# Experts stage: seven norm chunks of the next block moved into the block ahead, with a wider rstd chain

**Profile.** One profiled execution on the slowest core, in us unless ns is written; L12 is line 12 of the kernel. 1 busy time (PEld: TensorE's weight loads), 2 busy tenths in 40 slices (PEclk: granted clock), 3 DMA queues, 4 the chain that ended last, 5 costly groups with the idle time before them and its releaser, 6 DMA issues. The chain is left out here.

```text
span 3964.0 us, 76958 instructions
## 1 busy us (share of the span) xinstructions
PE 3057.7 (77%) x21582; PEld 2017.1 (51%) x21582; DVE 3133.3 (79%) x6959; ACT 2605.7 (66%) x6555; POOL 2946.3 (74%) x3110
## 2 busy tenths in 40 slices
PE   6999966777777777777776488788877878888888
PEld 3666655666666666666665243344333333444333
DVE  4777757999999999999999277777777777777778
ACT  2556646777777777777777366666666666666666
POOL 1333455999999999999999677677777766776776
PEclk8999985555555555555555688989899989989889
DMA  3678684555555555555552421323122221323211
GB/s 151 195 224 234 190 235 122 154 151 152 150 154 149 154 151 151 150 152 150 152 153 82 159 102 65 118 69 116 65 83 98 70 105 65 120 71 111 70 37 38
DMA packets 710303, 507.13 MB, mean 128 GB/s; under 512 B 374869, under 2 KB 671925, under 8 KB 704694
## 3 DMA queue, kind: packets, MB, share of 16 engines
q1 hardware_dynamic: 709814, 501.50, 42.1%
HBM read 312.17 MB, written 188.77 MB: 126 GB/s over the span
## 5 line engine op out<-in xcount | busy, mean ns | idle before, releaser
L1516 ACT ACTIVATE part<-pair,gate 128x128 f32<-128x128 f32 x2304 | 656.9, 371 | 465.1 <-PE pair L1411 258.7
L958 POOL TENSOR_TENSOR rstd<-var,mhalf 96x8 f32<-96x8 f32 x384 | 806.8, 2101 | 64.0 <-DVE var L1131 46.6
L1005 PE MATMUL pair<-t_w,shared 55*96 55x96 f32 x8192 | 812.8, 386 | 52.7 <-ACT sv L1055 31.6
L1005 PEld LDWEIGHTS pair<-t_w,shared 55*96 55x96 f32 x8192 | 745.4, 268 | 128.2 <-ACT sv L1055 98.0
L1590 POOL TENSOR_TENSOR part<-part 128x256 f32<-128x256 f32 x576 | 418.8, 727 | 434.4 <-ACT part L1516 434.0
L1063 ACT ACTIVATE y_t<-y_t,rstd 96x128 f32<-96x128 f32 x1536 | 507.1, 404 | 354.4 <-POOL rstd L958 354.2
L1014 PE MATMUL bank<-ident,y_t 96*128 96x96 f32 x1536 | 350.9, 382 | 418.0 <-POOL y_t L967 417.3
L1731 DVE SCALAR_TENSOR_TENSOR fin<-pair,gate,fin 128x128 f32<-128x128 f32 x1728 | 606.3, 351 | 62.1
L1119 DVE TENSOR_TENSOR y_t<-sv,y_t 96x768 f32<-96x768 f32 x512 | 497.7, 999 | 116.4 <-ACT sv L1055 115.1
L1411 PE MATMUL pair<-ew_hi,tok_hi 128*128 128x512 f16 x1152 | 473.9, 411 | 144.3 <-DVE fin L1731 102.3
L1126 DVE BATCH_NORM_STATS2 stats<-y_t 96x6 f32<-96x256 f32 x1536 | 534.1, 404 | 0.0
(11 more groups left out here) (250 smaller groups left out, 6199.8 us busy)
## 6 DMA issues: line engine op xcount, KB each, us to landing
shared<-v_tokens SPq DMA_DIRECT2D x768, 96.0 KB
shared<-u_tokens SPq DMA_DIRECT2D x384, 192.0 KB, 2.6
v_tokens<-o_v SPq DMA_DIRECT2D x192, 192.0 KB, 2.5
u_tokens<-o_u SPq DMA_DIRECT2D x192, 192.0 KB, 2.9
z_cols<-zt SPq DMA_DIRECT2D x192, 192.0 KB, 2.8
z_rows<-zt SPq DMA_DIRECT2D x192, 192.0 KB, 2.7
zc<-z_cols SPq DMA_DIRECT2D x8, 4608.0 KB, 14.0
zr<-z_rows SPq DMA_DIRECT2D x64, 576.0 KB, 3.8
```

The lines of the kernel that those rows point to most:

```text
L958: nc.gpsimd.tensor_tensor(rstd[0:LINE, n % 3, :, :], var[0:LINE, n % 3, :, :], mhalf[0:LINE, 0:1].unsqueeze(2).to_broadcast([LINE, CH, 2]) ...
L1005: mm = nc.tensor.matmul(out[:, :, c, :], v_t[VR * r:VR * r + VK, k % 2, o, :, c], t_w[VR * r:VR * r + VK, o * CB + c, :].rearrange("p (m d ...
L1516: last = nc.scalar.activation(part[:, t % PR, e, :], pair[1][:, t % 2, e * C:(e + 1) * C], ACT.Copy, scale=gate[:, p, t, 4 + e:5 + e])
```

**Old kernel.**

- median of three runs: 3966.72 us
- lowest, highest: 3960.28, 3968.34 us
- profiled execution: 3965.84 us, its span 3964.0 us
- granted TensorE clock, mean: 0.749 of full speed
- TensorE busy, span: 3057.7 us (77%)
- VectorE busy, span: 3133.3 us (79%)
- GpSimd busy, span: 2946.3 us (74%)
- ScalarE busy, span: 2605.7 us (66%)

**Task.**

```python
def _mixer(x, W_in, b_in, dw_w, dw_b, gamma, beta, W_out, b_out):
    u, v = jnp.split(x @ W_in.T + b_in, 2, axis=-1)
    v = depthwise_conv7(v, dw_w) + dw_b
    y = silu(u) * silu(v)
    return (layernorm(y) * gamma + beta) @ W_out.T + b_out
...
x = x + conv(_ln_c(x))                 # mean of four reading directions, weight 0.25
t = _to_tokens(x)                      # 8 x 9216 tokens of 128
n = _ln_t(t)
p, i = top_k(softmax(n @ router_w + router_b), 2)
p = p / p.sum(-1)
t = t + sum_k p[k] * (n @ expert_w[i[k]] + expert_b[i[k]])
x = _from_tokens(t, x)
```

**Change tried.**

- The norm chunk n of a block goes to slot `norm_slot(n)`, from -7 (seven slots before its predecessor's first tile) to 6, in place of slots 0 to 11. The z sums and splits on GpSimd and ScalarE keep their lead over the projection and so move with it.
- Centring follows the projection by two slots, not one, and the variance sum by three.
- The rstd chain has its steps further apart: variance rows copied in slot 9, turned in 11, inverse in 11, Newton step in 13 (before: the slot after the inverse), turned back in 15, split in 15 and 16. Spreading begins in slot 19 as before.
- ScalarE copies the router's logits to SBUF, and the gate chain reads the copy; the first variance sum waits for the copy and no longer for the gates.
- x is loaded in 12 chunks per block, not 3.

```diff
+        logits = sb("logits", [128, BT, E])
...
-        ZS, ZH, PJ, CE, VA = -1 - LEAD, 1 - LEAD, 0, 1, 2
-        VCOPY, VTURN, VCHAIN, RTURN, RSPLIT, SPREAD0 = KC + 2, KC + 3, KC + 3, KC + 5, KC + 6, KC + 7
+        ZS, ZH, PJ, CE, VA = -1 - LEAD, 1 - LEAD, 0, 2, 3
+        FIRST_SLOT = LN_FIRST + ZS
+        VCOPY, VTURN, VCHAIN, RTURN, RSPLIT, SPREAD0 = LN_LAST + VA, LN_LAST + 5, LN_LAST + 5, LN_LAST + 9, LN_LAST + 9, LN_LAST + 13
...
+        def norm_slot(n):
+            return LN_FIRST + n * (LN_LAST - LN_FIRST) // (KC - 1)
+
+        def chunks(s, stage):
+            return [n for n in range(KC) if norm_slot(n) + stage == s]
...
@@ TensorE
                 def var(at, n):
                     if n == 0:
-                        after(pe, s_gate, at(1))
+                        after(pe, s_lc, at(1))
...
                 def norm_steps(at, p, s):
-                    if 0 <= s - PJ < KC:
-                        project(at, s - PJ)
-                    if 0 <= s - CE < KC:
-                        centre(at, p, s - CE)
-                    if 0 <= s - VA < KC:
-                        var(at, s - VA)
+                    for n in chunks(s, PJ):
+                        project(at, n)
+                    for n in chunks(s, CE):
+                        centre(at, p, n)
+                    for n in chunks(s, VA):
+                        var(at, n)
...
                         if ahead >= 1:
                             norm_steps(at.then(1), (k + 1) % 2, s)
+                        if ahead >= 2:
+                            norm_steps(at.then(2), k % 2, s - BT)
...
@@ ScalarE
+                def logits_out(at):
+                    act.wait_ge(s_lg, at(KC, KC))
+                    after(act, s_gate, at(1))
+                    nc.scalar.activation(logits[:, :, :].rearrange("p t e -> p (t e)"), bank[2][:, 0:BT * E], ACT.Copy
+                                         ).then_inc(s_lc, 1)
...
+                    if s == GATE0:
+                        logits_out(at)
...
@@ VectorE
-                lg = bank[2][:, 0:BT * E].rearrange("p (t e) -> p t e", e=E)
+                lg = logits[:, :, :]
...
                 def gates_top(at):
-                    dve.wait_ge(s_lg, at(KC, KC))
+                    dve.wait_ge(s_lc, at(1, 1))
...
                     if s == VCHAIN:
                         inverse(at)
-                    if s == VCHAIN + 1:
+                    if s == VCHAIN + 2:
                         newton(at)
                     if s == RSPLIT:
                         split(at)
+                    if s == RSPLIT + 1:
+                        split_rest(at)
...
-XP = 4
+XP = 1
 XG = KC // XP
...
+LN_FIRST, LN_LAST = -7, 6
```

More of the change, by code:

```diff
@@ L1251, in experts @@
         s_lg = sem("logits_done")
+        s_lc = sem("logits_copied")
         s_ch = sem("gate_chain")
@@ L1275, in experts @@
         assert spread_slot(KC - 1) + 3 <= GATE0
+        assert BT + norm_slot(0) > spread_slot(KC - 1) and BT + norm_slot(0) + VA > GATE0
         def tb(n):
@@ L1315, in _ @@
                     load_zr(sp, 0, k)
-                    if k < XG:
-                        load_x(0, k)
+                    for p in range(k * XG // ZG, (k + 1) * XG // ZG):
+                        load_x(0, p)
                 for p in range(XG):
@@ L1322, in _ @@
                 for b in range(NBL):
-                    if b > 0:
-                        store(b - 1, KC - 2)
                     if b + 2 < NBL:
                         next_zr(b + 2, 0)
+                        next_zr(b + 2, 1)
                     if b > 0:
-                        store(b - 1, KC - 1)
-                        if b + 1 < NBL:
-                            load_x(b + 1, XG - 1)
+                        for n in (KC - 2, KC - 1):
+                            store(b - 1, n)
+                            if b + 1 < NBL:
+                                load_x(b + 1, n)
                     if b + 2 < NBL:
-                        next_zr(b + 2, 1)
+                        next_zr(b + 2, 2)
                     store(b, 0)
                     if b + 2 < NBL:
-                        next_zr(b + 2, 2)
+                        load_x(b + 2, 0)
                         if b % BPI == 0:
@@ L1340, in _ @@
                     if b + 2 < NBL:
+                        load_x(b + 2, 1)
                         next_zr(b + 2, 3)
@@ L1453, in block_of @@
                             norm_steps(at.then(1), (k + 1) % 2, s)
-                for s in range(0, BT):
+                        if ahead >= 2:
+                            norm_steps(at.then(2), k % 2, s - BT)
+                for s in range(FIRST_SLOT, BT):
                     norm_steps(At(0, 0), 0, s)
+                    norm_steps(At(0, 1), 1, s - BT)
                 expert(At(0, 0), 0, 0, 1, s_part, s_eb)
@@ L1497, in norm_steps @@
                 def norm_steps(at, p, s):
-                    if 0 <= s - CE < KC:
-                        centred(at, s - CE)
+                    for n in chunks(s, ZH):
+                        z_high(at, n)
+                    for n in chunks(s, CE):
+                        centred(at, n)
                     if s == VCOPY:
@@ L1526, in block_of @@
                             gated(at.then(1), (k + 1) % 2, 0)
[L1527 to L1530, removed]
                         if ahead >= 1:
                             norm_steps(at.then(1), (k + 1) % 2, s)
-                for s in range(ZH, BT):
-                    if s - ZH < KC:
-                        z_high(At(0, 0), s - ZH)
+                        if ahead >= 2:
+                            norm_steps(at.then(2), k % 2, s - BT)
+                for s in range(FIRST_SLOT, BT):
                     norm_steps(At(0, 0), 0, s)
-                    if s - ZH >= BT:
-                        z_high(At(0, 1), s - ZH - BT)
+                    norm_steps(At(0, 1), 1, s - BT)
                 gated(At(0, 0), 0, 0)
@@ L1580, in low, with norm_steps @@
                                             ALU.subtract).then_inc(s_tl, 1)
-                def norm_steps(at, p, s):
+                def norm_steps(at, h, p, s):
+                    for n in chunks(s, ZS):
+                        z_sum(at, h, n)
+                    for n in chunks(s, ZH):
+                        z_low(at, n)
                     for n in range(KC):
@@ L1600, in block_of @@
                             part_sum(at.then(1), 0)
[L1601 to L1608, removed]
-                        if ahead >= 1:
[L1610 to L1615, removed]
-                        constants()
[L1617 to L1623, removed]
+                        if ahead >= 1:
+                            norm_steps(at.then(1), (k + 1) % BPI, (k + 1) % 2, s)
+                        if ahead >= 2:
+                            norm_steps(at.then(2), k % BPI, k % 2, s - BT)
+                for s in range(FIRST_SLOT, BT):
+                    norm_steps(At(0, 0), 0, 0, s)
+                    if s == norm_slot(KC - 1) + ZS:
+                        constants()
+                    norm_steps(At(0, 1), 1, 1, s - BT)
                 part_sum(At(0, 0), 0)
@@ L1667, in split, with split_rest @@
                     rstd_link(at, 6, nc.vector.tensor_tensor(rest[:, 0, :], rows, vparts[:, :], ALU.subtract))
+                def split_rest(at):
                     nc.vector.tensor_copy(vparts[32:64, :], rest[32:64, 0, :])
@@ L1701, in gates_first @@
                                                                in0=oh[:, :, :].rearrange("p t e -> p (t e)"), scalar=-1e30,
-                                                               in1=bank[2][:, 0:BT * E], op0=ALU.mult, op1=ALU.add))
+                                                               in1=logits[:, :, :].rearrange("p t e -> p (t e)"), op0=ALU.mult, op1=ALU.add))
                     link(at, 7, nc.vector.tensor_reduce(m1[:, :], l2[:, :, :], AX.X, ALU.max))
@@ L1743, in norm_steps @@
                 def norm_steps(at, p, s):
-                    if 0 <= s - PJ < KC:
-                        residual(at, p, s - PJ)
+                    for n in chunks(s, PJ):
+                        residual(at, p, n)
                     if s == VCHAIN:
                         inverse(at)
-                    if s == VCHAIN + 1:
+                    if s == VCHAIN + 2:
                         newton(at)
@@ L1777, in block_of @@
                             norm_steps(at.then(1), (k + 1) % 2, s)
-                for s in range(BT):
+                        if ahead >= 2:
+                            norm_steps(at.then(2), k % 2, s - BT)
+                for s in range(FIRST_SLOT, BT):
                     norm_steps(At(0, 0), 0, s)
+                    norm_steps(At(0, 1), 1, s - BT)
                 block_of(0, 0, 2)
```

**After the run.** About level: a run takes 0.13% more time than it did.

| | before | changed |
|---|---|---|
| median of 20 runs | 3966.45 us | 3971.07 us |
| lowest, highest | 3959.64, 3971.74 us | 3965.78, 3976.81 us |
| ratio, 95% interval | | 1.0013 (1.0007 to 1.0019) |
| profiled execution, its span | 3965.84, 3964.0 us | 3969.28, 3967.2 us |
| VectorE busy | 3133.3 us | 3174.5 us |

The forecast gain of 37 us is missing; the kernel is 4.6 us slower. VectorE runs the same 6959 instructions and is busy 41.2 us longer. One correction to what stands above: slot -1 gets no chunk, so six chunks lie ahead of the block (slots -7 to -2), not seven.

A forecast was written before the change was run, and what follows sets the result against it. No engine bounds the whole 107.5 us block; VectorE, 82 us busy, is nearest to a floor. Terms net about -2.5 us per block, -37 over 15 block changes, taking 3966.7 to 3930 us, range 3880 to 3980.

The forecast's parts named there:

- Idle time of VectorE out of the TensorE-bound slots: Full TensorE stretch of the block: about five twelfths of VectorE's 12.25 idle us should go, -5.1 us per block.
- The wider rstd chain: Rstd chain stretch: answers come slots before they are asked for, taking half of 2.9 idle us, -1.5 us per block.
- GpSimd's z work among the low parts of the tokens (tok_lo): Z sums and z_low parts begin among tok_lo parts, where GpSimd was 19.2 of 24 us busy: +2 us per block.
- The gate chain: Seven residuals of 608 ns land beside VectorE's gate chain and the gates come later: +3 us per block.
- The change of block: At the block's change, where ScalarE waits 7.4 us for the gates, residuals fill some of the hole: -1 us per block.
- The prologue and the last block change little: Both ends of the experts stage: little change expected, no size given.
- The strongest way to the other side: Projection waits for a late residual, TensorE falls to half clock: 3 us more per block, about 4010 us; slower 0.22.

**Why the prediction was wrong.**

The forecast was 3930 us: per block 7.6 us less idle time and 5 us of new cost, times 15 block changes, with seven chunks moved ahead where the program moves six. Measured were 3971 us against 3966, with 107.2 us per block against 107.4: slots 0 to 25 (a slot is one tile) became 11.5 us shorter and slots 25 to 35 11.5 us longer. All figures by slots are averages over blocks 2 to 13.

- **Idle time of VectorE out of the TensorE-bound slots, -5.1 forecast.** Right: in slots 0 to 13 VectorE's idle time went from 14.4 to 9.2 us, -5.2. The size is partly luck, as it was worked out with seven chunks moved and from 12.25 idle us. The stretch itself became 8.0 us shorter, since VectorE also had 2.8 us less to do there; that work, residuals above all, came back at the block's end.
- **The wider rstd chain, -1.5 forecast.** Right in mechanism and undersized: VectorE's idle time in slots 13 to 19 went from 3.4 to 1.1 us, -2.3, and slots 19 to 25 gave 0.9 more.
- **GpSimd's z work among the low parts of the tokens (tok_lo), +2 forecast.** This is the step that failed. The z work is, for each chunk, a sum of z's rows and columns and the low float16 part of z. Slots 25 to 30 went from 11.35 to 17.60 us, +6.25, with VectorE idle 5.7 us longer and GpSimd busy 17.2 of the 17.6 us. The page before had what was needed: GpSimd was already busy 19.2 of 24 us there. A slot of about 2 to 3 us now holds the part sums, which add up experts 4 to 7 (1.2), a z sum (1.2) and two tok_lo or z_low parts (0.9 each): 4.2 us, and 4.1 was measured in each of slots 27 to 29. The forecast averaged the load over the block where it had to be summed by slot. With the z work made small the stretch fell to 12.25 us.
- **The gate chain, +3 forecast.** It was +5.3 (18.3 to 23.5), nearly all of it VectorE's busy time, which rose from 16.3 to 21.4 us. Five residuals make 3.1 of it. The rest is a term that the sum lacked, VectorE's own gate operations growing: they went from 8.7 to 11.0 us per block, beside GpSimd's z work, which before had met few of them. Making the z work small gave back 2.3 us and brought the gate operations back to 8.7; making the residuals small gave back 1.2. The Trainium skill, SBUF — State Buffer, in the section on who interferes with whom, states that a VectorE instruction with two SBUF inputs contends with a GpSimd instruction that reads SBUF, and that one with at most one such input, outside the 2-port modes, does not. The traces agree: the logits' subtraction took 6.77 us once beside GpSimd when it read a copy in SBUF, and 457 ns in all 16 blocks when it read PSUM.
- **The change of block, -1 forecast.** It hardly came: slot 35 to 36 went only from 3.29 to 3.11 us. ScalarE's wait for the gates did fall, from 7.4 to 0.9 us in the blocks compared and from 89 to 13 us over blocks 2 to 13, but over the same blocks its wait for VectorE's gated products rose from 53 to 97 us. What it no longer waited for at the gates it waited for in part elsewhere.
- **"The prologue and the last block change little".** Each changed much, +18.7 us up to the first tile and -11.9 in the last block but one. The net of 6.8 us is more than the 3.2 us by which the profiled executions differ.
- **The strongest way to the other side, 4010 us by a late residual and a fallen clock.** It named the wrong place. Averaged over blocks 2 to 13 the granted clock of slots 30 to 35 was 0.84 against 0.86 before, over whole blocks it rose from 0.91 to 0.94, and with small residuals the kernel gained only 14.5 us.

The main cause: the moved chunks carry GpSimd's z work with them into slots where GpSimd has no room and where it holds up VectorE's gate chain. With that work cut to 8 of 384 columns, the changed kernel takes 3854.9 us and the kernel before 3942.5: moving the chunks is worth 87.6 us without it and -4.6 us with it. Moving only three chunks cures the first collision (slots 25 to 30 back at 11.33 us) and pays the same stretching in the gate chain, for 3973.9 us.

Open stays why the early stages, whose code is the same in all these kernels, ended up to 7.8 us apart in the profiled executions.

**What to carry to other kernels.**

A piece of work that is moved to fill one engine's hole takes its producers on other engines along; add up, slot by slot and for every engine, what each slot will then hold, as the fullest engine sets that slot even when its average is 74%. A chain of small VectorE operations on SBUF tiles is a poor place to put GpSimd work beside: either let one operand come from PSUM in all of them (not tried here), or keep GpSimd's long operations out of those slots. Price a change of a pipeline's lead at both ends too: here the start grew by 18.7 us and the last block but one gave back 11.9.

**What the runs showed of the hardware.**

- A VectorE tensor_tensor with both operands in SBUF waited 6.77 us, through six GpSimd operations queued back to back, and ended when GpSimd's run did. The Trainium skill, SBUF — State Buffer, section on the two separate sides, calls the shared ports an exclusive lock for the length of an instruction; here the wait outlasted several instructions of the holder.
- In the steady blocks of the changed kernel the operations of this kind grew to means of 1.3 us at most, 0.9 us over their own 457 ns, which is less than one z sum (1.2 us). GpSimd's operations can grow too. In the kernel with three chunks moved, ahead of the first block, the two engines' operations alternate; there a z sum took 1.39 us in place of 1.18 and a z_low part 1.12 in place of 0.91:

```profile
2290.73 1.12 POOL L1593 TENSOR_TENSOR z_lo<-zr,z_hi 128x384 f16<-128x384 f32 x1
2291.82 1.39 POOL L1588 TENSOR_TENSOR zr<-zr,zc 128x384 f32<-128x384 f32 x1
```

- Casts on VectorE were stretched as well: the last one of the rstd split went from 351 to a mean of 882 ns in the changed kernel. In the one block looked at it started 0.05 us behind a GpSimd part sum of 0.72 us and ended 0.2 us behind that sum's end; that the sum held it up is likely and was not tested.
